# Spreading the score column without TensorE: a square turn on VectorE and two DMAs

**Profile.** The page is one execution under the profiler, slowest core; times in us unless marked ns, Lnnn a source line. Parts: engine busy times, 40 slices in busy tenths (PEclk is TensorE's granted clock), DMA queues, the critical chain, the costliest instruction groups (busy, mean ns, idle before and its releaser), DMA issues.

```text
span 346.0 us, 7220 instructions
## 1 busy us (share of the span) xinstructions
PE 336.0 (97%) x2400; PEld 316.9 (92%) x2400; DVE 255.8 (74%) x603; ACT 215.4 (62%) x484; POOL 48.4 (14%) x139
## 2 busy tenths in 40 slices
PE   7999999999999999999999999999999999999991
PEld 6899999989999998999999899999989999898990
DVE  1586878687787868778786887778788777876863
ACT  3476267465875646677564766756576674657655
POOL 1202010111110011111011111101111100111232
PEclk9999999999999999999999999999999999999998
DMA  7614602507052150704316070340706134012013
GB/s 262 284 48 196 243 3 95 210 0 304 0 213 91 62 241 0 303 0 179 124 30 273 0 294 9 138 165 16 287 0 258 45 114 190 0 61 63 16 48 123
DMA packets 10885, 43.15 MB, mean 125 GB/s; under 512 B 1269, under 2 KB 2552, under 8 KB 8824
## 3 DMA queue, kind: packets, MB, share of 16 engines
q1 hardware_dynamic: 8168, 35.13, 26.6%
q10 hardware_dynamic: 2704, 7.87, 5.8%
HBM read 34.61 MB, written 8.39 MB: 124 GB/s over the span
## 4 chain that ended last, share of the span: by engine, by line
PE 95%; DMA 2%; DVE 1%; ACT 1%; POOL 1%; issue 0%; ACTq 0%; POOLq 0%; DVEq 0%
PE ps_u L350 9%; PE ps_u L354 9%; PE ps_u L352 9%; PE ps_a L302 9%; PE ps_a L300 9%; PE ps_a L301 9%; PE ps_u L367 9%; PE ps_u L366 9%; PE ps_u L365 9%; PE ps_b L322 4%; PE ps_b L321 4%; PE ps_b L320 4%; PE ps_z L332 2%; DMA xT_in<-xT_dram 2%; PE ps_u L320 1%; PE ps_u L321 1%
## 5 line engine op out<-in xcount | busy, mean ns | idle before, releaser
L350 PE MATMUL ps_u<-g_hi,al_hi 128*128 128x258 f32 x256 | 73.7, 288 | 0.0
L354 PE MATMUL ps_u<-g_hi,al_lo 128*128 128x258 f32 x256 | 72.2, 282 | 0.0
L352 PE MATMUL ps_u<-g_lo,al_hi 128*128 128x256 f32 x256 | 72.0, 281 | 0.0
L367 PE MATMUL ps_u<-v_hi,al_lo 128*128 128x256 f32 x252 | 71.1, 282 | 0.0
L365 PE MATMUL ps_u<-v_hi,al_hi 128*128 128x256 f32 x252 | 71.0, 282 | 0.0
L366 PE MATMUL ps_u<-v_lo,al_hi 128*128 128x256 f32 x252 | 70.7, 281 | 0.0
L300 PE MATMUL ps_a<-w_hi,xT_hi 128*128 128x512 f32 x128 | 50.8, 397 | 0.0
L302 PE MATMUL ps_a<-w_hi,xT_lo 128*128 128x512 f32 x128 | 50.7, 396 | 0.0
L301 PE MATMUL ps_a<-w_lo,xT_hi 128*128 128x512 f32 x128 | 50.7, 396 | 0.0
L639 DVE SCALAR_TENSOR_TENSOR alpha<-alpha,factors,adj_in 128x512 f32<-128x512 f32 x64 | 45.3, 749 | 7.0 <-ACT alpha L480 6.3
L352 PEld LDWEIGHTS ps_u<-g_lo,al_hi 128*128 128x128 f32 x256 | 48.6, 190 | 0.7
(11 more groups left out here) (78 smaller groups left out, 657.5 us busy)
## 6 DMA issues: line engine op xcount, KB each, us to landing
adj_in<-adjT_dram SPq DMA_DIRECT2D x16, 1024.0 KB, 4.8
x_in<-x_dram SPq DMA_DIRECT2D x16, 512.0 KB, 5.5
xT_in<-xT_dram SPq DMA_DIRECT2D x15, 512.0 KB, 6.2
out_dram<-res ACTq DMA_DIRECT2D x14, 512.0 KB, 2.8
w_raw<-Wk_dram SPq DMA_DIRECT2D x3, 256.0 KB, 4.7
xT_in<-xT_dram ACTq DMA_DIRECT2D x2, 256.0 KB, 5.6
out_dram<-res SPq DMA_DIRECT2D x1, 512.0 KB, 3.1
out_dram<-res SPq DMA_DIRECT2D x2, 256.0 KB, 2.0
```

Of the source, the lines that this page charges most:

```text
L350: nc.tensor.matmul(ps_u[:, b, 0:U1], al_hi[u][:, j, cols], g2_hi[u][:, j, :], start=j == 0, stop=False)
L352: nc.tensor.matmul(ps_u[:, b, 0:D], al_hi[u][:, j, cols], g2_lo[u][:, j, :], start=False, stop=False)
L354: end = nc.tensor.matmul(ps_u[:, b, 0:U1], al_lo[u][:, j, cols], g2_hi[u][:, j, :], start=False, stop=j == NB - 1)
L367: end = nc.tensor.matmul(bank, al_lo[u][:, j, cols], v_hi[u][:, j, :], start=False, stop=j == NB - 1)
```

**Timings so far.**

| | before |
|---|---|
| median of 3 runs | 346.98 us (346.96 to 347.08) |
| the profiled execution, its time | 347.81 us |
| its span | 346.0 us |
| granted TensorE clock | 0.996 |
| busy PE / DVE / ACT / POOL | 97% / 74% / 62% / 14% |
| chain that ended last | PE 95%, DMA 2%, DVE, ACT, POOL 1% each |
| share of `ps_z` (L332) in that chain | 2% |
| PE busy in each 40 us from 80 to 280 us | 40.00 us |
| DVE, ACT busy in the 40 us from 120 us | 31.10, 25.68 us |
| L480 exponential, 128x512, x64 | 689 ns each; four in a row 2.42 us |
| L639 times_adj, 128x512, x64 | 749 ns each |
| L645 al_lo, 128x1024, x32 | 1216 ns each |
| L488 al_hi, 128x1024, two in a row | 2.01 us |
| L624 leave_b, 128x258, x56 | 424 ns each |
| matmuls into `ps_u`, 256 columns | 281 to 288 ns each, 0.12 us from start to start |
| matmuls into `ps_a`, 512 columns | 396 ns each, 0.23 us from start to start |
| DMA busy | 32% of the 16 engines' time in the loop, 124 to 131 GB/s |
| adj_in load, 1024 KB | 4.8 us from issue to landing |
| out store, 512 KB | 2.8 us from issue to landing |

**Computes.**

```python
Xw = X @ Wv + bv
sj = Xw @ aw[:d, 0]
si = Xw @ aw[d:, 0]
e = leaky_relu(sj[:, None, :] + si[:, :, None] + ab[0], negative_slope=0.2)
alpha = A * exp(e)
transition = alpha / (sum(alpha, axis=-1, keepdims=True) + 1e-12)
H = 0; Xk = X
for k in range(3):
    H = H + Xk @ Wk[k] + bk[k]
    Xk = einsum('bij,bjd->bid', transition, Xk)
x = layernorm(X + relu(H), axis=-1)
```

**Patch.** The first two graphs keep the TensorE transposes, now into a bank of `ps_b`. For the other fourteen, VectorE transposes 32x32 squares of the column of scores (each block's column repeated 8 times to fill a square) into `si_turn` once the fourth block of `products_b` has left PSUM. SyncE stores 16 rows of 32 values of that tile as a row of 512 values in DRAM, waits for the store, and loads the row into all 128 partitions of `si_wide`. ScalarE computes the four exponentials of a graph from `si_wide` in the next step, between its evictions, and VectorE's first `times_adj` of a graph moves there too. `products_b` gets a second PSUM bank, freed by `ps_z`, and its blocks stand one place earlier in TensorE's order. SyncE's order of loads is changed so that the two new DMAs of a step stand among them.

```diff
...
@@ -55,6 +56,7 @@
     xT_of = xT.rearrange("(q u) p k n -> q u p k n", u=PAR)
     adjT_of = adjT.rearrange("(q u) p b n -> q u p b n", u=PAR)
     x_of = x.rearrange("(q u) (p b) d -> q u p (b d)", u=PAR, b=NB)
+    row_of = si_row.rearrange("o (b q f) -> q (o b) f", b=NB, f=SQUARE)
     out_of = out.rearrange("(q u) (p b) d -> q u p (b d)", u=PAR, b=NB)
 
     def done(g4, n):
@@ -90,6 +92,8 @@
         g0s = [sb(f"g0s{u}", [P, NB, WB]) for u in range(PAR)]
         g1 = [sb(f"g1_{u}", [P, NB, D]) for u in range(PAR)]
         factors = [sb(f"factors{u}", [P, NB, 2]) for u in range(PAR)]
+        si_turn = sb("si_turn", [P, SQUARE])
+        si_wide = sb("si_wide", [P, N])
         g2_hi = [sb(f"g2_hi{u}", [P, NB, U1], F32R) for u in range(PAR)]
         g2_lo = [sb(f"g2_lo{u}", [P, NB, D], F32R) for u in range(PAR)]
         alpha = sb("alpha", [P, NB, N])
@@ -113,8 +117,7 @@
         res = [sb(f"res{u}", [P, NB, D]) for u in range(PAR)]
 
         ps_a = ps("ps_a", [P, 2, WA])
-        ps_b = ps("ps_b", [P, 512])
-        ps_z = ps("ps_z", [P, N])
+        ps_b = ps("ps_b", [P, 2, 512])
         ps_u = ps("ps_u", [P, NB, 512])
 
 
...
@@ -202,17 +208,42 @@
             load_xT(0, 1, first=True)
             load_adj(0, 0, first=True)
             load_adj(0, 1, first=True)
-            for u in range(PAR):
-                load_xT(1, u)
-                load_adj(1, u)
-                load_x(0, u, first=True)
-            with sp.Fori(2, G // PAR, 1) as q:
-                for u in range(PAR):
-                    load_xT(q, u)
-                    load_adj(q, u)
-                    load_x(q - 1, u)
-            for u in range(PAR):
-                load_x(G // PAR - 1, u)
+            def spread_si(g4):
+
+                sp.wait_ge(si_turned, done(g4, -4))
+                sp.dma_start(row_of, si_turn[0:P:SQUARE // NB, :]).then_inc(si_row_stored, 16)
+                sp.wait_ge(si_row_stored, 4 * g4 - 16)
+                sp.wait_ge(exp_done, g4)
+                sp.dma_start(si_wide[:, :], si_row.to_broadcast([P, N])).then_inc(si_spread, 16)
+
+            load_xT(1, 0)
+            load_adj(1, 0)
+            load_x(0, 0, first=True)
+            load_xT(1, 1)
+            load_x(0, 1, first=True)
+
+            load_adj(1, 1)
+            spread_si(8)
+            load_x(1, 0)
+            load_xT(2, 0)
+            load_adj(2, 0)
+            spread_si(12)
+            load_x(1, 1)
+            load_xT(2, 1)
+            with sp.Fori(1, G // PAR - 2, 1) as q:
+                load_adj(q + 1, 1)
+                spread_si(8 * q + 8)
+                load_x(q + 1, 0)
+                load_xT(q + 2, 0)
+                load_adj(q + 2, 0)
+                spread_si(8 * q + 12)
+                load_x(q + 1, 1)
+                load_xT(q + 2, 1)
+            load_adj(G // PAR - 1, 1)
+            spread_si(4 * G - 8)
+            load_x(G // PAR - 1, 0)
+            spread_si(4 * G - 4)
+            load_x(G // PAR - 1, 1)
 
 
             results = [r[:, :, :].rearrange("p b d -> p (b d)") for r in res]
@@ -310,11 +341,11 @@
                 elif b == 0:
                     pe.wait_ge(x_split, done(g4, 4))
                 if not start:
-                    pe.wait_ge(g0s_ready, done(g4, b))
+                    pe.wait_ge(g0s_ready, done(g4, b - 1))
                 elif g4 > 0:
                     pe.wait_ge(g0s_ready, done(g4, b - 3))
                 rows = slice(b * P, (b + 1) * P)
-                bank = ps_u[:, b, 0:WB] if start else ps_b[:, 0:WB]
+                bank = ps_u[:, b, 0:WB] if start else ps_b[:, b % 2, 0:WB]
                 for k in range(KB):
                     cols = slice(WA, WA + WB)
                     nc.tensor.matmul(bank, xT_hi[u][:, k, rows], w_hi[:, k, cols], start=k == 0, stop=False)
@@ -323,13 +354,13 @@
                                            stop=k == KB - 1)
                 end.then_inc(wb_done, 1)
 
-            def spread_si(g4, u):
+            def spread_early_si(g4, u):
 
                 pe.wait_ge(g0s_ready, done(g4, 4))
-                if not isinstance(g4, int) or g4 > 0:
+                if g4 > 0:
                     pe.wait_ge(exp_done, g4)
                 for b in range(NB):
-                    end = nc.tensor.transpose(ps_z[:, b * P:(b + 1) * P],
+                    end = nc.tensor.transpose(ps_b[:, 0, b * P:(b + 1) * P],
                                               g0s[u][:, b, SI:SI + 1].to_broadcast([P, P]), ident[:, :])
                 end.then_inc(z_done, 4)
 
...
@@ -410,10 +441,11 @@
             pe.wait_ge(ones_ready, 2)
             for b in ALL:
                 apply_1(0, 0, b, sources=ALL[:2])
-            spread_si(4, 1)
+            spread_early_si(4, 1)
             products_a(4, 1, [0])
             for b in ALL:
                 apply_1(0, 0, b, sources=ALL[2:])
+            pe.wait_ge(exp_done, 8)
             with pe.Fori(0, LOOPED, 8) as pair4:
                 for u in range(PAR):
                     g4 = pair4 + 4 * u
@@ -421,15 +453,14 @@
                     products_b(g4 + 8, u, 0)
                     products_a(g4 + 4, 1 - u, ALL[3:])
                     apply_2(g4, u, 0)
+                    products_b(g4 + 8, u, 1)
                     apply_2(g4, u, 1)
                     apply_2(g4, u, 2)
-                    products_b(g4 + 8, u, 1)
+                    products_b(g4 + 8, u, 2)
                     apply_2(g4, u, 3)
-                    products_b(g4 + 8, u, 2)
+                    products_b(g4 + 8, u, 3)
                     apply_1(g4 + 4, 1 - u, 0)
-                    products_b(g4 + 8, u, 3)
                     apply_1(g4 + 4, 1 - u, 1)
-                    spread_si(g4 + 8, u)
                     apply_1(g4 + 4, 1 - u, 2)
                     products_a(g4 + 8, u, [0])
                     apply_1(g4 + 4, 1 - u, 3)
...
@@ -473,11 +504,15 @@
 
             def exponential(g4, u, b):
 
-                if b == 0:
+                early = isinstance(g4, int) and g4 < 8
+                if b == 0 and early:
                     act.wait_ge(z_done, done(g4, 4))
-                    if not isinstance(g4, int) or g4 > 0:
+                    if g4 > 0:
                         act.wait_ge(al_ready, g4)
-                nc.scalar.activation(alpha[:, b, :], ps_z[:, :], ACT.Exp, scale=-0.8, bias=g0s[u][:, b, SJ:SJ + 1])\
+                elif b == 0:
+                    act.wait_ge(si_spread, 4 * g4 - 16)
+                    act.wait_ge(al_ready, g4)
+                nc.scalar.activation(alpha[:, b, :], ps_b[:, 0, :] if early else si_wide[:, :], ACT.Exp, scale=-0.8, bias=g0s[u][:, b, SJ:SJ + 1])\
                     .then_inc(exp_done, 1)
 
             def alpha_high(g4, u, half):
@@ -559,8 +594,15 @@
                 v_high(g4, u, 0)
                 leave_a(g4 + 4, 1 - u, 1)
                 v_high(g4, u, 1)
+                if not first:
+                    exponential(g4 + 4, 1 - u, 0)
+                    exponential(g4 + 4, 1 - u, 1)
                 leave_a(g4 + 4, 1 - u, 2)
+                if not first:
+                    exponential(g4 + 4, 1 - u, 2)
                 leave_a(g4 + 4, 1 - u, 3)
+                if not first:
+                    exponential(g4 + 4, 1 - u, 3)
                 alpha_high(g4 + 4, 1 - u, 0)
                 alpha_high(g4 + 4, 1 - u, 1)
                 if not first:
@@ -570,9 +612,6 @@
                     factor(g4 + 8, u)
                 if split:
                     split_x(g4 + 12, 1 - u, xT_loads)
-                if prepare:
-                    for b in range(NB):
-                        exponential(g4 + 8, u, b)
                 deviations(g4, u, 0, stores)
 
             LAST = G // PAR - 1
@@ -590,6 +629,8 @@
             v_high(LOOPED, 0, 0)
             leave_a(LOOPED + 4, 1, 1)
             v_high(LOOPED, 0, 1)
+            for b in range(NB):
+                exponential(LOOPED + 4, 1, b)
             leave_a(LOOPED + 4, 1, 2)
             alpha_high(LOOPED + 4, 1, 0)
             leave_a(LOOPED + 4, 1, 3)
@@ -620,9 +661,17 @@
                 dve.wait_ge(wb_done, done(g4, b + 1))
                 if not isinstance(g4, int) or g4 >= 8:
                     dve.wait_ge(h_done, done(g4, b - 7))
-                bank = ps_u[:, b, 0:WB] if start else ps_b[:, 0:WB]
+                bank = ps_u[:, b, 0:WB] if start else ps_b[:, b % 2, 0:WB]
                 nc.vector.tensor_tensor(g0s[u][:, b, :], bank, bias_row[:, :], ALU.add)\
                     .then_inc(g0s_ready, 1)
+
+            def turn_si(g4, u):
+
+                dve.wait_ge(g0s_ready, done(g4, 4))
+                if not isinstance(g4, int) or g4 >= 12:
+                    dve.wait_ge(si_row_stored, 4 * g4 - 32)
+                scores = g0s[u][:, :, SI:SI + 1].to_broadcast([P, NB, SQUARE // NB])
+                nc.vector.transpose(si_turn[:, :].rearrange("p (b r) -> p b r", b=NB), scores).then_inc(si_turned, 4)
 
             def g2_low(g4, u, b):
```

(45 more changed lines are left out.)

**Effect.** Change in run time: -1.3%.

| | before | after |
|---|---|---|
| median | 347.03 us (346.96 to 347.26, 4 runs) | 342.83 us (342.31 to 343.02, 4 runs) |
| ratio to before | | 0.9871, 95% interval 0.9845 to 0.9897 |
| the profiled execution, its time | 347.81 us | 342.86 us |
| its span | 346.0 us | 341.3 us |
| granted TensorE clock | 0.996 | 0.992 |

The time fell by 4.2 us. The forecast was 342.2 us with a range of 340.4 to 346.0.

A forecast was written before the change was run, and what follows sets the result against it. The prediction took TensorE to bound all the work of the loop, never idle between 80 and 280 us. Sum: 347.0 - 6.2 + 1.0 for the end + 0.4 for small waits = 342.2 us, range 340.4 to 346.0.

The forecast's parts named there:

- Fourteen groups of transposes worth 6.2 us: Looped steps on TensorE: four transposes take 0.44 us of the chain; removing fourteen groups saves 14 x 0.44 = 6.2 us.
- Two DMAs with 8 us of room and no wait: Score spread in the loop: scores leave PSUM at 167.8 us, exponentials start behind v_hi at 176.1; no wait expected.
- `al_lo` half a microsecond early, small waits of 0.4 us: First aggregation in the loop: last al_lo near 166.2 us, TensorE needs it near 166.9; small waits add 0.4 us.
- 1 us in the last part: After the loop, no products_b fill the time: al_lo comes near 327 us instead of 325.2, TensorE waits about 1 us.

**Why the prediction was right, and where it was off.**

The kernel takes 342.83 us where the kernel before took 347.03, and 342.2 was forecast; the direction and the mechanism held. The main cause is that TensorE bounds the loop without a gap, and the change takes fourteen groups of four transposes out of its queue, 0.43 us a step. With the four transposes alone put back, into PSUM that nobody reads, the changed kernel took 349.01 us, slower than the 347.23 of the kernel before beside it; with the transposes alone left out of the kernel before, so that it reads the scores of an earlier graph, it took 341.41 us. The loop steps of that kernel and of the changed one differ by 0.1 us in 279.

The forecast lies nearer than its terms. Put together from the stages of the two traces, the sum is 347.0 - 6.0 for the steps + 1.4 for the last part + 0.5 for the end = 342.9 us. The forecast had 6.2, 1.0 and nothing there, and 0.4 us for waits in the loop, which never came. That these 0.4 us stand in for the 0.4 by which the last part was undersized is luck.

Point by point:

- **Fourteen groups of transposes worth 6.2 us.** Right. The period of a step went from 20.42 to 19.98 us, and the fourteen steps from 285.14 to 279.11 us, 6.0 us less. The term came from the 0.44 us that a group takes of the chain of waits, and not from the busy time of the instructions: four at 0.27 us would have been 1.1 us a step and 15 us in all, far too much, since matmuls overlap. The Trainium skill's page "TensorE: Matmul & The Clock Gate", in Part 4 on the transpose, gives about 275 ns for one transpose of 128x128 in a kernel's context (in another type); the 272 ns of one here agree with it, and the 0.11 us that one costs the queue is in neither figure.
- **Two DMAs with 8 us of room and no wait.** Right that there is none, and right about the room: from the turn to the first exponential it is 8.0 us. What the DMAs take of it was misjudged. The only price given was the 2.0 us in which a 256 KB store landed; here 0.2 us pass up to the issue of the store and 1.6 from there to the issue of the load, but the load lands 4.5 us after its issue. That leaves 1.6 us. The Trainium skill's page "DMA: Bandwidth & Descriptors", in "Anatomy of one DMA", has a fixed part of about 2 us and then bytes by 436 GB/s (fitted on GpSimd's queue), an estimate of 2.6 us for the 256 KB load. A load with nothing right behind it landed in 3.2 us here, and one with 1 MB of loads right behind it in 4.5, so the measurement is above the page's line in both.
- **That slack is the whole margin.** The exponentials come before `al_lo` (the low halves of the matrix that TensorE aggregates with), `al_lo` comes before the last score block in VectorE's order, and that block is what the DMAs carry to the next exponentials: 2.63 us from the end of `al_lo` to the store's issue, 1.61 to the load's, 4.5 for the landing and 9.63 from exponential to the end of `al_lo` make 18.4 us in a period of 19.98. With the row loaded twice, 3.2 us more, the sum is 21.6 us; the steps took 21.4 us in the mean once they had settled, and the kernel 362.72 us in its one execution. The number put on record for that run was 382 us, because it priced the second load at 4.6 us; the loop was checked against the run with the 3.2 us that the run itself showed. The prediction treated the DMAs and `al_lo` as two separate slacks and missed that they are one loop.
- **`al_lo` half a microsecond early, small waits of 0.4 us.** The term came out at nothing. In the loop the second `al_lo` ends at 162.4 us and TensorE gets to its first reader at about 163.7, so 1.3 us early; it waited nowhere in the loop.
- **1 us in the last part.** Right in place, mis-sized a little: 18.53 us for 17.12, 1.4 us. There no score products (`products_b`) stand ahead of the first aggregation. The forecast named `al_lo` alone, but the longer of the two waits, 0.7 us, is for the first `h` of VectorE (the step that empties the PSUM bank which TensorE writes next), which stands in VectorE's queue behind the first `al_lo` and another split, `g_lo`; the wait for the second `al_lo` is 0.2 us. With the last graph treated as before, exponentials a step earlier, the last part took 17.14 us and the waits were gone.
- **Start and end.** Not in the sum. In the two traces the start is 0.6 us shorter and the end 0.5 us longer. The start took 34.5 to 35.8 us in five of the six traces and 38.5 in the sixth, and the execution traced before was 0.8 us above its median, so this 0.6 us can't be credited to the change. -6.0 + 1.4 + 0.5 = -4.1 us is what is left, and the medians give -4.2. Of the 0.5 us, 0.15 us lie between the last matmul and the last activation and come back in the two other kernels that keep the late last part; the rest is the landing of the last store, and its cause stays open.

**What to carry to other kernels.**

Where an engine is busy without a gap, an operation taken off it is worth the distance it puts between its neighbours in the queue, not its duration; read that from the chain of waits. Before moving a handover to DMA, follow the path all the way round to its own next start: slacks that look separate may be one loop, and its sum against the period is the real margin. Look at the parts outside the loop separately, since work that fills a wait in the loop may be missing there.

**What the runs showed of the hardware.**

- The same 256 KB load of one DRAM row into 128 partitions landed in 3.0 to 3.4 us (median 3.2) when the next DMA was issued only after it, and in 4.2 to 5.1 us (mostly 4.5) when two loads of 512 KB each were issued about 0.5 and 1.0 us behind it on the same queue. In the last two graphs only one such load follows, and there it landed in 3.8 us. The runs don't show by what way the later loads delay it.
- Four TensorE transposes cost 0.43 to 0.45 us in a queue of dense matmuls, at 272 ns for one.
- At the start TensorE ran at half its speed for a time that differs between executions. In the kernel with the last graph treated as before, the matmuls of 512 columns at 17 us stood 0.43 us apart, and 0.23 us from 19 us on; in the other five kernels the wide distances ended between 9.3 and 12.0 us. The views print a granted clock of 1.00 for both stretches, but each packed trace has its first clock record only where the distances narrow, at 18.8 us in that kernel and at 9.3 to 12.0 us in the others, so the 1.00 ahead of it is a missing record. What makes it later in one execution stays open.
- The clock can fall after a short wait. With the row loaded twice, a wait of 2.3 us in the last part was followed by 3.2 us of matmuls 0.21 us apart, at a granted clock of 0.52, the lower of its two levels (1.2 GHz):

```profile
338.00:341.50 3.50, 3.21 (x15) 3.21 (x16) 3.29 (x10) 2.34 (x7) 1.85 (x4) 0.52 0.00 0
341.50:345.00 3.50, 3.50 (x31) 3.50 (x31) 1.20 (x4) 0.87 (x3) 0.00 (x0) 1.00 0.38 150
```

  The same followed a wait of 1.7 us at 82 us of that kernel. Its ten waits of 0.8 to 1.5 us in the loop had no such sequel, nor had the waits of 0.7 and 0.2 us in the changed kernel. So a wait that grows can cost more than its length: 15 matmuls at 0.21 instead of 0.12 us are 1.4 us on top of 2.3.
